# Two-layer graph attention on one core: where the first adjacency transfers stand, what the packs, the start and the end wait for, and new positions in the static orders

**Profiler page.** The page is one execution under the profiler, slowest core; times in us unless marked ns, Lnnn a source line. Parts: engine busy times, 40 slices in busy tenths (PEclk is TensorE's granted clock), DMA queues, the critical chain, the costliest instruction groups (busy, mean ns, idle before and its releaser), DMA issues.

```text
span 390.2 us, 6282 instructions
## 1 busy us (share of the span) xinstructions
PE 244.3 (63%) x1874; PEld 210.2 (54%) x1874; DVE 262.3 (67%) x1174; ACT 243.4 (62%) x415; POOL 155.2 (40%) x244
## 2 busy tenths in 40 slices
PE   0076776576676776586859587756653886374770
PEld 0065664454565655475748586645642785264760
DVE  3986789958487875568959897882440595044891
ACT  1399999798689896597979884449960211021240
POOL 8200051753664523412605224000777577575100
PEclk9999999867876999969898899968685599686795
DMA  5999999999997999987897324102212134223211
GB/s 159 386 411 391 354 291 405 395 357 397 418 334 266 354 394 401 314 330 265 315 415 260 139 50 91 36 28 87 54 47 52 30 70 84 48 55 82 50 55 30
DMA packets 30821, 84.85 MB, mean 217 GB/s; under 512 B 3712, under 2 KB 20608, under 8 KB 22592
## 3 DMA queue, kind: packets, MB, share of 16 engines
q1 hardware_dynamic: 26816, 76.03, 52.1%
q0 software_dynamic: 3968, 8.39, 10.1%
HBM read 77.98 MB, written 6.42 MB: 216 GB/s over the span
## 4 chain that ended last, share of the span: by engine, by line
issue 26%; DMA 17%; ACT 14%; PE 13%; DVE 13%; POOL 11%; SPq 2%; another core or an unknown queue 2%; ACTq 0%; DVEq 0%; POOLq 0%
DMA room<-table,idx 11%; POOL room L481 8%; ACT room L775 7%; DMA room<-in_adj 6%; PE psum L650 5%; PE psum L666 3%; POOL d_room L492 3%; DVE e_room L1114 2%; PE psum L642 2%; ACT general_small L743 1%; DVE h_buf L1133 1%; SPq L428 1%; ACT d_room L802 1%; ACT d_room L808 1%
## 5 line engine op out<-in xcount | busy, mean ns | idle before, releaser
L481 POOL DMA_INDIRECT room<-table,idx x124 | 122.8, 990 | 145.8 <-DVE idx L1079 68.7
L775 ACT ACTIVATE room<-room,minus_half 128x2048 fp8e4<-128x2048 int32 x64 | 126.7, 2000 | 8.2 <-DMA room<-in_adj 5.9
L581 PE MATMUL psum<-room,powers 128*128 128x256 fp8e4 x480 | 72.5, 302 | 35.7 <-ACT room L775 32.5
L650 PE MATMUL psum<-room,e_room 128*128 128x132 f32 x416 | 67.9, 306 | 15.9 <-issue 12.9
L581 PEld LDWEIGHTS psum<-room,powers 128*128 128x128 bf16 x480 | 48.2, 108 | 51.1 <-ACT room L775 24.7
L650 PEld LDWEIGHTS psum<-room,e_room 128*128 128x128 f32 x416 | 59.4, 214 | 18.6 <-issue 14.4
L815 ACT ACTIVATE e_buf<-h_buf 128x256 f32<-128x256 f32 x32 | 13.2, 414 | 71.7 <-DVE h_buf L1133 60.6
L492 POOL TENSOR_TENSOR d_room<-d_room,room 128x256 f32<-128x256 f32 x32 | 21.4, 692 | 60.6 <-ACT room L782 40.0
L642 PE MATMUL psum<-layer,fill_part 128*128 128x132 f32 x120 | 25.1, 346 | 26.7 <-DVE h_buf L1133 22.6
L642 PEld LDWEIGHTS psum<-layer,fill_part 128*128 128x128 f32 x120 | 19.9, 236 | 31.3 <-DVE h_buf L1133 25.6
L1131 DVE RECIPROCAL rec<-psum 128x2 f32<-128x2 f32 x32 | 5.3, 166 | 45.0 <-remote 24.8
(11 more groups left out here) (137 smaller groups left out, 470.1 us busy)
## 6 DMA issues: line engine op xcount, KB each, us to landing
room<-in_adj SPq DMA_DIRECT2D x64, 1024.0 KB
table<-room SPq DMA_DIRECT2D x16, 264.0 KB, 4.5
x_sb<-in_x SPq DMA_DIRECT2D x8, 256.0 KB, 5.9
out_x<-x_sb SPq DMA_DIRECT2D x16, 128.0 KB
room<-table,idx POOLq DMA_INDIRECT x124
layer<-in_L_gnn_a SPq DMA_DIRECT2D x2, 128.0 KB, 4.2
layer<-in_L_gnn_W SPq DMA_DIRECT2D x2, 64.0 KB, 3.3
```

The source lines that it names most:

```text
L481: nc.gpsimd.indirect_dma_start(rows_of(layer, u, c), None, tables[layer][:, :], bass.IndirectOffsetOnAxis(ap=mem["idx"][:, e:e + 1], axis= ...
L581: last = nc.tensor.matmul(words(u, i), powers[:, s, :], of, start=(s == 0), stop=(s == PLANES - 1))
L650: last = nc.tensor.matmul(acc(layer, u)[:, i, :], weights_of(n)[:, i * P:(i + 1) * P], rows_of(layer, u, i if c < 0 else OWN[u] + c), star ...
L775: nc.scalar.activation(packed[tile % PACK_RING][:, h * HALF:(h + 1) * HALF], adj_sb[m % ADJ_RING], ACT.Sign, bias=mem["minus_half"], accum ...
```

**Starting point.**

| what | value |
|---|---|
| median of 3 runs | 393.35 us (389.29 to 395.05) |
| profiled execution, its own time | 391.8 us |
| its span | 390.2 us |
| busy: PE, DVE, ACT, POOL | 63%, 67%, 62%, 40% of the span |
| all 64 packs (L775) | 126.7 us, 2,000 ns each, from 17.3 to 229.9 us |
| all 124 gathers (L481) | 122.8 us, 990 ns each |
| last update of x (L1142) | issued at 382.82 us, 0.42 us |
| DMA | 84.85 MB, mean 217 GB/s |

**Computes.**

```python
def attention(h, adj, W, a):
    Wh = h @ W
    e = (Wh @ a[:128, 0])[:, None] + (Wh @ a[128:, 0])[None, :]
    e = jnp.where(e > 0, e, 0.2 * e)
    e = jnp.where(adj > 0, e, -9e15)
    return jax.nn.elu(jax.nn.softmax(e, axis=1) @ Wh)

def reference(x, adj, W0, a0, W1, a1):
    x = x + attention(jnp.maximum(_layernorm(x), 0.0), adj, W0, a0)
    x = x + attention(jnp.maximum(_layernorm(x), 0.0), adj, W1, a1)
    return x
```

**Patch.** The identity matrix is no longer made in a block of its own ahead of the five engines' block: GpSimd makes it first in its own program, and TensorE's first transposition waits for it. SyncE issues the first four adjacency transfers between the chunks of x (x0, weights, adjacency 0, x1, x2, second weights, adjacency 1, x3, x4, adjacency 2, x5, x6, adjacency 3, x7), where it issued them behind all of x. The first pack waits for two constants (the identity and the -0.5 that it reads) instead of all of them. The dense pair of layer 2 finishes fourth instead of fifth. The verdict is copied out two pairs earlier, and the wait for the last stores is moved from the end of SyncE's program to behind the branch. Nearly all positions in the lists are new. The general kernel, which doesn't run for these inputs, gets smaller loops.

```diff
 FINISH_ORDER = [[0, 1, 2, 3, 4, 5, 6, 7, 8, 9, 10, 11, 12, -1, 13, 14],
-                [0, 1, 2, 3, -1, 4, 5, 6, 7, 8, 9, 10, 11, 12, 13, 14]]
+                [0, 1, 2, -1, 3, 4, 5, 6, 7, 8, 9, 10, 11, 12, 13, 14]]
...
     "pack": (
-        3, 5, 9, 10, 14, 20, 25, 29, 33, 35, 47, 48, 50, 51, 52, 53, 58, 64, 65, 66, 67, 69, 71, 73, 75, 78, 81, 83,
-        86, 88, 91, 99, 100, 102, 106, 111, 112, 114, 115, 119, 120, 121, 124, 128, 129, 130, 133, 136, 137, 139,
-        151, 155, 156, 159, 160, 163, 164, 168, 179, 180, 184, 198, 201, 206),
+        1, 5, 10, 14, 20, 22, 25, 29, 31, 33, 37, 42, 45, 47, 52, 57, 62, 64, 66, 67, 70, 73, 76, 78, 81, 82, 85,
+        88, 94, 95, 96, 98, 100, 104, 105, 108, 109, 112, 114, 117, 125, 127, 129, 132, 133, 135, 136, 142, 147,
+        148, 150, 153, 154, 156, 158, 159, 162, 164, 167, 169, 172, 174, 178, 185),
...
+EARLY = [[1, 2], [3, 4], [5, 6], [7]]
+
+MADE_IDENT, MADE_HALF = 1, 2
...
-        stored = sem("stored")
+        stored = mem["stored"]
...
             load_x(0)
             load_weights(0)
-            for c in range(1, BLOCKS):
-                load_x(c)
-                if c == 2:
-                    load_weights(1)
+
+            for m, chunks in enumerate(EARLY):
+                load_adj(m)
+                for c in chunks:
+                    load_x(c)
+                    if c == 2:
+                        load_weights(1)
...
                 if at in load_at:
-                    load_adj(load_at[at])
+                    load_adj(ADJ_RING + load_at[at])
...
-            sp.wait_ge(stored, 16 * len(FINISH_ORDER[1]))
...
             def turn_h(layer, i, c):
+                if layer == 0 and i == 0:
+                    pe.wait_ge(made, MADE_IDENT)
...
                 if m == 0:
-                    act.wait_ge(made, MADE)
+                    act.wait_ge(made, MADE_HALF)
...
+            def say():
+                dve.wait_ge(counted, 1)
+                nc.vector.tensor_copy(mem["verdict_int"][:, :], psum[0:1, h_bank, 0:1]).then_inc(judging, 1)
...
                     if FINISHED[i] == (1, "listed", 0):
                         judge()
-            dve.wait_ge(counted, 1)
-            nc.vector.tensor_copy(mem["verdict_int"][:, :], psum[0:1, h_bank, 0:1]).then_inc(judging, 1)
+                    if FINISHED[i] == (1, "listed", JUDGE - 1):
+                        say()
             dve.wait_ge(judging, 8)
...
+            nc.gpsimd.memset(mem["ident"][:, :], 0.0).then_inc(zeroed, 1)
+            pool.wait_ge(zeroed, 1)
+            nc.gpsimd.affine_select(out=mem["ident"][:, :], in_=mem["ident"][:, :], compare_op=ALU.not_equal, fill=1.0,
+                                    base=0, pattern=[[-1, P]], channel_multiplier=1).then_inc(made, 1)
+            nc.gpsimd.memset(mem["minus_half"][:, :], -0.5).then_inc(made, 1)
...
-        zeroed, ready = sem("zeroed"), sem("ready")
-        with nc.Block() as block:
-            @block.gpsimd
-            def _(pool):
-                nc.gpsimd.memset(mem["ident"][:, :], 0.0).then_inc(zeroed, 1)
-                pool.wait_ge(zeroed, 1)
-                nc.gpsimd.affine_select(out=mem["ident"][:, :], in_=mem["ident"][:, :], compare_op=ALU.not_equal, fill=1.0,
-                                        base=0, pattern=[[-1, P]], channel_multiplier=1).then_inc(ready, 1)
-                pool.wait_ge(ready, 1)
...
+        nc.sync.wait_ge(mem["stored"], stores)
```

More of the change, by code:

```diff
@@ L109 @@
     "moments1": (
-        0, 1, 2, 4),
+        0, 4, 7, 18),
+    "logit_weights": (
+        1, 5),
     "refine1": (
-        3, 7, 12, 17),
+        2, 6, 15, 26),
     "normalise": (
-        5, 10, 14, 19, 22, 25, 29, 33, 185, 203, 204, 216, 226, 237, 239, 242),
-    "logit_weights": (
-        6, 43),
+        3, 12, 16, 24, 27, 28, 30, 38, 184, 198, 218, 231, 234, 237, 240, 242),
+    "keep_values": (
+        8, 10, 19, 20, 23, 29, 31, 32, 34, 36, 37, 40, 41, 43, 44, 46),
     "keep_edges": (
-        8, 9, 11, 16, 18, 20, 21, 28),
@@ L119 @@
-    "keep_values": (
-        13, 15, 23, 24, 26, 27, 30, 31, 34, 35, 37, 38, 39, 41, 42, 44),
+        9, 11, 13, 14, 17, 21, 22, 25),
     "find_words": (
-        32, 47, 52, 58, 65, 80, 95, 110, 122, 133, 144, 164, 176, 187, 207),
+        33, 45, 51, 56, 66, 79, 91, 104, 117, 130, 146, 158, 166, 175, 195),
     "find_neighbours": (
-        36, 48, 55, 60, 67, 82, 97, 114, 126, 137, 148, 166, 179, 192, 211),
+        35, 47, 53, 59, 71, 83, 96, 108, 126, 135, 150, 161, 172, 178, 200),
     "place_rows": (
-        40, 51, 59, 68, 81, 96, 106, 121, 132, 140, 153, 169, 183, 197, 214),
+        39, 52, 60, 73, 84, 95, 105, 118, 131, 144, 155, 165, 176, 189, 203),
@@ L127 @@
     "spread_rows": (
-        45, 54, 61, 73, 84, 98, 111, 123, 136, 146, 157, 173, 188, 201, 217),
+        42, 54, 65, 78, 89, 97, 109, 124, 136, 148, 160, 167, 183, 194, 207),
     "split_s": (
-        46, 243),
+        48, 243),
+    "finish": (
+        49, 244),
     "select": (
-        49, 56, 66, 79, 91, 103, 118, 127, 138, 150, 160, 177, 193, 205, 222),
-    "finish": (
-        50, 244),
+        50, 57, 67, 80, 92, 102, 114, 128, 140, 151, 162, 173, 186, 197, 211),
     "fill_row": (
-        53, 246),
+        55, 246),
@@ L137 @@
     "edge_slopes": (
-        57, 62, 74, 85, 100, 112, 124, 134, 147, 159, 168, 186, 206, 212, 228, 257, 274, 288, 301, 309, 315, 319,
-        328, 336, 341, 347, 353, 359, 365, 371),
+        58, 69, 81, 94, 106, 115, 127, 139, 152, 164, 177, 187, 206, 208, 219, 258, 275, 290, 301, 308, 313, 322,
+        329, 335, 341, 347, 353, 359, 365, 371),
     "mask": (
[4 rows of a table removed]
[4 rows of a table added]
         344, 345, 349, 350, 351, 355, 356, 357, 361, 362, 363, 367, 368, 369, 373, 374),
     "divide": (
-        83, 99, 113, 125, 135, 145, 152, 165, 174, 180, 191, 198, 215, 221, 227, 234, 271, 287, 300, 308, 320, 321,
@@ L148 @@
-        326, 329, 335, 342, 348, 354, 360, 366, 372, 376),
+        75, 90, 100, 110, 123, 137, 147, 159, 170, 182, 196, 201, 216, 217, 222, 226, 297, 298, 302, 317, 318, 321,
+        323, 330, 336, 342, 348, 354, 360, 366, 372, 376),
     "update": (
-        90, 104, 115, 128, 139, 149, 155, 167, 178, 184, 194, 202, 218, 225, 231, 238, 299, 302, 307, 310, 325, 327,
-        330, 334, 340, 346, 352, 358, 364, 370, 375, 377),
+        93, 107, 122, 125, 129, 149, 153, 163, 174, 185, 199, 204, 220, 224, 227, 230, 299, 300, 307, 319, 320, 324,
@@ L152 @@
+        328, 334, 340, 346, 352, 358, 364, 370, 375, 377),
     "moments2": (
-        120, 158, 170, 181, 196, 229, 233, 240),
+        138, 188, 202, 225, 229, 233, 236, 239),
     "refine2": (
-        182, 199, 200, 213, 224, 235, 236, 241),
+        141, 191, 205, 228, 232, 235, 238, 241),
     "edge_sums": (
@@ L158 @@
     "mask_dense": (
-        247, 248, 249, 250, 251, 252, 253, 254, 255, 256, 258, 259, 266, 267, 268, 269, 270, 272, 273, 275, 276,
-        282, 283, 284, 285, 286, 289, 290, 295, 296, 297, 298),
+        247, 248, 249, 250, 251, 252, 253, 254, 255, 256, 257, 259, 260, 267, 268, 269, 270, 271, 272, 273, 274,
+        276, 277, 283, 284, 285, 286, 287, 288, 289, 291, 292),
 }
@@ L164 @@
     "pack": (
[3 rows of a table removed]
[3 rows of a table added]
     "relu": (
-        7, 17, 21, 26, 30, 34, 37, 45, 191, 207, 209, 218, 224, 233, 238, 244),
+        3, 13, 17, 26, 30, 32, 36, 44, 199, 200, 217, 225, 229, 232, 238, 242),
     "keep_row": (
-        13, 234),
+        4, 235),
     "root1": (
-        0, 1, 2, 4),
+        0, 2, 7, 21),
     "root2": (
-        123, 158, 167, 183, 202, 227, 230, 235),
+        145, 193, 204, 219, 224, 226, 230, 234),
     "keep_edges": (
-        6, 8, 11, 12, 15, 16, 22, 46),
+        6, 9, 11, 12, 15, 16, 23, 24),
     "weigh": (
-        68, 76, 85, 96, 109, 117, 125, 132, 143, 157, 165, 186, 208, 214, 225, 290, 308, 313, 317, 320, 321, 322,
-        329, 333, 335, 338, 341, 344, 347, 350),
+        75, 86, 97, 107, 116, 126, 134, 146, 155, 166, 177, 189, 208, 210, 215, 291, 309, 310, 315, 318, 319, 328,
+        329, 332, 335, 338, 341, 344, 347, 350),
     "keep_values": (
-        199, 200, 210, 211, 212, 213, 220, 222, 228, 229, 236, 239, 242, 245, 248, 250),
+        201, 206, 207, 209, 220, 222, 227, 228, 231, 233, 236, 239, 243, 245, 247, 249),
     "spread_from": (
-        49, 59, 72, 82, 90, 104, 113, 122, 131, 138, 154, 166, 185, 203, 215),
+        43, 65, 80, 91, 99, 106, 115, 128, 137, 149, 157, 165, 176, 194, 205),
     "slope_dense": (
[3 rows of a table removed]
[3 rows of a table added]
     "weigh_dense": (
[3 rows of a table removed]
[3 rows of a table added]
     "elu_relu": (
-        92, 108, 116, 126, 134, 140, 152, 161, 169, 181, 195, 204, 216, 219, 223, 231, 305, 312, 315, 318, 323, 324,
-        327, 330, 332, 336, 339, 342, 345, 348, 351, 353),
+        92, 102, 110, 120, 130, 143, 151, 160, 170, 182, 197, 202, 211, 212, 216, 221, 311, 313, 316, 320, 322, 324,
```

(113 more changed lines are left out.)

**Predicted.** The prediction took the adjacency stream to bound the kernel until about 210 us. Start 2.5 plus end 1.5 gave 4.0 us, new positions 1 to 2 us more; 393.35 - 5.5 is about 388 us, range 381 to 394.

**Effect.** Run time went down by 4.0%.

The changed kernel took 377.02 us in the median of ten runs (373.19 to 380.96), the kernel before 393.03 us in the ten runs that go with them (389.07 to 397.46). The ratio is 0.960, with a 95% interval of 0.9545 to 0.966: 4.0% faster, some 16 us.

What follows compares the result with a forecast made beforehand.

Steps and rivals of the forecast that it cites:

- The sign: Whole kernel: faster, 388.0 us from 393.35; chances 0.25 faster by over 2%, 0.68 within 2%, 0.07 slower by over 2%.
- The step that failed: Layer 1: bound by the adjacency stream until about 210 us; new positions gain 1 to 2 us in layer 2.
- the adjacency stream: Until about 210 us: DMA share 1.01, later 0.95, taken as the limit, so packs beginning sooner don't alone deliver bytes sooner.
- The start: First 10 us: 1.1 us from the dropped block, 1.4 us from adjacency transfers queued between small ones, 2.5 us in all.
- some 8: First pack: may begin some 8 us sooner, no longer behind the transfer that ended 17.2 us into the span.
- The predicted danger: Layer 1: late x and the new order delay table and lists, layer 2's start by 7 us or so net: 396 us.
- The end: End of kernel: the 1.5 us wait for the last store runs beside the verdict's read and the branch, saving 1.5 us.
- the stretch where I had put its gain: Long second layer, DMA engines mostly idle and order decides: new positions gain 1 to 2 us, with little ground.

Runs made afterwards that it cites:

- slopes earlier: Changed kernel with VectorE's edge slopes of pairs 2 to 11 moved back to right before spread_rows of the next pair: 394.03 us, ratio to before 0.998.

**Why the prediction was wrong.**

The prediction was 388 us with a range of 381 to 394; measured were 377.0 us, 4% under before. The sign was right, the size and the place of the gain were not.

**The step that failed: that layer 1 is bound by the adjacency stream until about 210 us, so that the new order could give only 1 to 2 us, and those in layer 2.** The new order alone gave about 12 us: the kernel before with only the new lists took 381.4 us, ratio 0.970 (0.9588 to 0.9807). It gave them in layer 1: the last list (the numbers of a pair's neighbours, which VectorE writes and GpSimd gathers by) came at 230.3 us instead of 246.7. The main cause is a wait of VectorE. In the old order VectorE's edge slopes of a pair, which read the rows that GpSimd gathers, stood so soon behind the issue of those gathers that VectorE sat in front of them. Over layer 1 (84 to 245 us) it waited 24.3 us in 12 places, in the kernel before:

```profile
DVE edge_x L1095 <- DMA room<-table,idx: 24.3, 12, 5.1
```

With these steps 11 to 15 places behind the list in VectorE's order (pairs 2 to 11), instead of 6 to 9, the wait is gone. And with only ten of these steps put back in the changed kernel, to 4 to 11 places behind the list, it was back with 35.3 us, and the kernel took 394.0 us, ratio to before 0.998 (0.9896 to 1.0073): all of the gain lost. The opposite change, only these steps moved in the old order, was not run.

This is how one such place looks. The kernel before, VectorE in order of time (start, us, engine, line, operation, and in brackets what ended the idle time before it):

```profile
157.21 0.17 DVE L1079 TENSOR_SCALAR idx<-chosen 128x2 uint32<-128x2 f32 x1
...
160.99 0.23 DVE L986 SCALAR_TENSOR_TENSOR place<-at,class_of 128x16 f32<-128x16 uint32 x1
166.36 0.17 DVE L1095 TENSOR_TENSOR edge_x<-edge_x,room 128x4 f32<-128x4 f32 x1 [5.14 <-DMA room<-table,idx]
...
167.18 0.74 DVE L1056 SCALAR_TENSOR_TENSOR room<-count_up,reach,room 128x128 f16<-128x128 f16 x2
```

At 157.21 us the list of pair 7 is written, and its four gathers go out behind it. By 161.2 VectorE comes to the slopes of this pair, before GpSimd has even issued the last of the four:

```profile
161.52 0.95 POOL L481 DMA_INDIRECT room<-table,idx  x1 [0.30 <-issue]
```

For 5.14 us nothing runs on VectorE, not even the search for the next pair (L1056 and on), whose input from ScalarE was there at 161.9 us. The same pair in the changed kernel:

```profile
148.29 0.17 DVE L1087 TENSOR_SCALAR idx<-chosen 128x2 uint32<-128x2 f32 x1
...
155.24 0.75 DVE L1064 SCALAR_TENSOR_TENSOR room<-count_up,reach,room 128x128 f16<-128x128 f16 x2 [0.93 <-ACT room L771]
...
158.49 0.17 DVE L1103 TENSOR_TENSOR edge_x<-edge_x,room 128x4 f32<-128x4 f32 x1
```

The slopes come 10.2 us behind the list instead of 9.15, but the time between is filled with the search (L1064 stands in front of them), and there is no bracket, so no wait. VectorE works in the order of its list; the Trainium skill says so on the page "DVE: scalar operands, raw-bit mode, write accounting and state across instructions" (Flops that outlive an instruction), and the rows agree.

What it is worth can be read between the lists of pair 5 and pair 14. The kernel before took 246.7 - 133.1 = 113.6 us, 12.6 us a pair, and the changed one 225.0 - 127.4 = 97.6 us, 10.8 a pair. With the new lists alone it was 10.8 too, with the ten steps put back 12.2. The stretch in the kernel before, in the changed one and with the ten steps put back (length, busy time of PE, PEld, DVE, ACT, POOL, PEclk, DMA share, GB/s):

```profile
133.10:246.70 113.60, 81.64 (x665) 71.42 (x666) 88.65 (x431) 87.94 (x128) 38.78 (x44) 0.92 0.75 266
127.40:225.00 97.60, 72.11 (x593) 61.95 (x592) 81.25 (x394) 81.10 (x114) 40.08 (x45) 0.93 0.76 298
136.85:246.95 110.10, 79.58 (x598) 68.56 (x597) 81.59 (x393) 81.94 (x114) 39.24 (x45) 0.84 0.69 246
```

The second and the third row are the clean comparison: VectorE does the same work, 81 to 82 us, and needs 12.5 us more for it. With the ten steps put back 20.1 us of waits for gathers came in, and its other waits fell from 12.7 to 4.7 us. (The granted clock of the third row is lower, 0.84 against 0.93, so the 12.5 may be somewhat high.) The 16 us between the first two rows are two things. VectorE's idle time fell by 8.6 us, from 25.0 to 16.3: 17.7 us of waits for gathers went, and the other waits rose from 3.3 to 12.7. The other 7.4 us are work that VectorE no longer does in this stretch but later; that part is put off and not saved.

**How I misread the adjacency stream.** A DMA share of 0.95 from 100 to 150 us looked like a limit. In the changed kernel the same stretch shows 1.01, and 396 GB/s instead of 354. From 100 to 200 us it moved 39.05 MB, the kernel before 34.02 MB. The ring of four buffers ran dry now and then. By the code the packs that free it wait for the search (through the ring of packed tiles) or stand behind steps of ScalarE that wait for VectorE's slopes. ScalarE's own waits show the second of these, in the kernel before (84 to 230 us) and in the changed one (84 to 200 us):

```profile
ACT weight L790 <- DVE weight L1097: 15.9, 8, 4.8
```

```profile
ACT weight L798 <- DVE weight L1105: 2.9, 1, 2.9
```

It is a symptom more than a cause, though: with fifteen packs moved ahead of such waits in the kernel before, the last adjacency transfer was issued 5.9 us sooner, the last list came no sooner (248.9 us against 246.7), and the kernel took 395.1 us, ratio 1.0065 (1.0011 to 1.0119). The stream followed the search; it didn't lead it. That the coupling runs through the ring of packed tiles is read from the code and wasn't tried by itself.

**The start (2.5 us predicted).** The block ahead of the five programs is gone as said: SyncE's first transfer starts at 0.82 us instead of 2.02. The first pack came at 10.9 us instead of 17.3, 6.4 us sooner where I had said some 8. But of the 4.5 us that the DMA engines had idled in the first 10 us, 3.6 are still idle (shares of 0.37 and 0.92 in the two halves, where they were 0.25 and 0.86). The early adjacency transfers are a different matter. With x put first again the changed kernel took 377.95 us, ratio 0.958 (0.947 to 0.9689), the same as with them within the intervals; its trace has the last pack 7.7 us later and the last update 2.5 us later. From the traces start and early loads together are worth 371.5 - 370.0 = 1.5 us at the last update, against the new lists alone; two traces of kernels that execute the same steps up to there lie 2.1 us apart, so this can't be told from nothing. The predicted danger, that late x delays layer 1, was real with the old lists: with all of the change but the lists the kernel took 397.3 us, ratio 1.010 (1.0038 to 1.0165), the last update 5.7 us later than before.

**The end (1.5 us predicted).** It was 4.7 us: 7.4 us from the start of the last update to the end before, 2.7 after. I counted the wait for the last store and overlooked a branch, so the term was too small by 3.2 us. The jump over the general kernel, before (the line is that of a helper), and after:

```profile
bacc.py:44 DVEq COMPARE_BRANCH  x1: 67/67/67, 386.1 to 386.1; - x1
bacc.py:44 PEldq COMPARE_BRANCH  x1: 4058/4058/4058, 386.2 to 386.2; - x1
```

```profile
L1683 DVEq COMPARE_BRANCH  x1: 67/67/67, 371.8 to 371.8; - x1
L1683 PEldq COMPARE_BRANCH  x1: 223/223/223, 371.9 to 371.9; - x1
```

Four engines take 45 to 67 ns for it, TensorE took 4,058 ns and now takes 223. With the old unrolled loops put back into the branch that isn't taken it took 3,378 ns and 5.2 us followed the last update instead of 2.7; the kernel took 379.4 us instead of 377.0, with overlapping intervals (ratios to before 0.9565 to 0.9715 and 0.9545 to 0.966). Of the rest, 7.4 - 5.2 = 2.2 us, 0.7 are the branch again (4,058 against 3,378 ns), and 1.5 came with the earlier verdict and the moved wait, as predicted. My sum had no term for the shorter loops, since they don't run.

**What layer 2 gave back.** The last list is 21.7 us sooner, the first gather of layer 2 14.6 us, the last gather 15.4 us, the last update 12.8 us. From the first to the last of GpSimd's 62 gathers it is 90.0 us before and 89.2 after, so the new order changed nothing in the stretch where I had put its gain. Most of the loss, 7.1 us, lies between the last list and that first gather (25.4 us before, 32.5 after), where layer 1 is finished and the heads of layer 2 (norm and projection) fill the table. The stretch before and after:

```profile
246.70:272.08 25.38, 15.42 (x171) 13.22 (x169) 16.69 (x81) 16.01 (x50) 0.94 (x1) 0.82 0.20 58
225.00:257.50 32.50, 21.08 (x210) 18.48 (x210) 24.30 (x120) 19.27 (x61) 0.95 (x2) 0.82 0.21 62
```

VectorE works 24.3 us in it instead of 16.7: the norm statistics of 20 row tiles instead of 12 and the scaling of 24 instead of 16, of which the old order had done the difference before its last list. The stretch is 32.5 to 34.1 us in all five kernels with the new order and 25.4 to 25.6 in the three with the old one. So some 7 of the 21.7 us at the last list were work put off; whether another order could save them wasn't tried. Another 2.6 us are lost between the last gather and the last update (20.7 us before, 23.3 after). There the last pairs come at the pace of TensorE. Three pairs of the changed kernel on the chain that ended last:

```profile
353.44 1.25 PE psum L650 x4
354.69 2.65 PE psum L658 x12
...
358.05 0.72 PE psum L650 x4
358.77 1.36 PE psum L658 x12
...
360.84 0.72 PE psum L650 x4
361.56 1.36 PE psum L658 x12
```

and the granted clock of the same stretches (PEclk is the last but two):

```profile
351.00:357.50 6.50, 5.61 (x24) 4.99 (x23) 3.36 (x13) 1.24 (x4) 0.00 (x0) 0.52 0.16 44
357.50:371.00 13.50, 7.04 (x54) 6.22 (x54) 11.12 (x38) 4.78 (x13) 0.00 (x0) 1.00 0.13 39
```

At 0.52, the level of 1.2 GHz, twelve matmuls took 2.65 us, at 1.00 (2.4 GHz) 1.36 us, and a pair 4.6 instead of 2.8 us. In the traces with only the new lists and with x first the last seven updates of x follow each other at 2.8 us or less (granted clock from the last gather to the last update 0.96 and 0.97), where the first two of these six steps took 3.8 and 4.6 us in the changed kernel (0.85), and their last update is 1.5 and 2.5 us behind that of the changed kernel, though their last gather is 6.1 and 7.9 us behind. So much of what the early loads won in layer 1 was spent here in the profiled executions. These are single traces, and two kernels with the same steps lie 2.1 us apart at the last update, so that the clock does so in each run isn't shown.

**What to carry to other kernels.**

In a kernel with a fixed order of steps per engine, look for the waits that an engine of middling load spends on data that another unit has just begun to fetch: here VectorE was 67% busy and still set the pace, since each of its waits for a gather held up the search behind it. Move the reader of the gather behind work that is ready, before anything is done to the transfers, and look at what the new order puts off: of the 21.7 us gained at the last list some 7 came back behind it. Don't take a DMA share of 0.95 for a limit without the rate beside it. Look at the sequencers' instructions behind the last piece of work too: here the length of code that never runs cost 3.2 us on TensorE's branch (3.38 against 0.22).

**What the runs showed of the hardware.**

- A branch that is taken over long code cost TensorE 4.06 us (kernel before), 3.62 us (old loops, new lists), 3.60 us (packs ahead) and 3.38 us (changed kernel with the old loops), but 0.22 us over the short one (changed kernel, x first, all but the lists, slopes earlier), and 45 to 67 ns on the other four engines in all eight traces. The Trainium skill, "Advanced Engine Details and Errata" (Control Flow Timing), gives a compare-and-branch some 108 ns. The measured numbers decide: the rows lie under it on four engines, and over it on TensorE, at 0.22 us about twice and at 3.38 us and more over thirty times. In the kernel before the instruction queues moved 0.05 MB in four packets between 383 and 391 us, in the changed one 0.01 MB in one packet between 370 and 373; that the time is spent on fetching instructions is a guess from that, and wasn't tried by itself.
- The same matmuls take nearly twice the time at the low clock level (2.65 against 1.36 us for twelve), so what is gained ahead of a stretch that TensorE paces may be lost in it.
